# First stage of a two-block transformer kernel: score maxima taken per head and PSUM bank, with another order of work, row layout and prologue

## The edit

The pair of banks is given up for the maximum: `maximum` now has two reductions, each waiting for its own matmul, and a matmul waits only for the reduction of its own bank. The copy of the maxima is a function of its own, `maxima_twice`. The two groups of rows lie together, at 0 and 50, the four rows of the maxima follow at 100, and only 104 of 128 rows are used; `kst` is no longer cleared. Every engine's `step` has another order, written as a plain list. In the prologue x is loaded first, the bias rows wait on a semaphore of their own, and the weights are split one by one between other work.

```diff
-ROW_M = 64 + ROW_D + 2
-ROWS_S = ROW_M
+HALF_ROWS = ROW_D + 2
+ROW_M = 2 * HALF_ROWS
+ROWS_T = ROW_M + 4
...
             def maximum(b, g):
-                dve.wait_ge(s["sc"], 8 * b + g + 1)
-                n = g // QUAD
-                v.tensor_reduce(nm[:, n, :, g % QUAD], PS[0:S, 0:2, 0:SK], AX.X, ALU.max, negate=True).then_inc(s["mx"], 1)
-                if g % QUAD == QUAD - 1:
-                    if b:
-                        dve.wait_ge(s["mT"], 2 * (b - 1) + n + 1)
-                    dve.wait_ge(s["mx"], 8 * b + g + 1)
-                    v.tensor_copy(nmd[:, n], spread(nm[:, n], 2, 2)).then_inc(s["mxd"], 1)
+                for half in range(2):
+                    dve.wait_ge(s["sc"], 2 * (8 * b + g) + half + 1)
+                    v.tensor_reduce(nm[:, g // QUAD, half, g % QUAD:g % QUAD + 1], PS[0:S, half, 0:SK], AX.X, ALU.max, negate=True).then_inc(s["mx"], 1)
+
+            def maxima_twice(b, n):
+                if b:
+                    dve.wait_ge(s["mT"], 2 * (b - 1) + n + 1)
+                dve.wait_ge(s["mx"], 2 * (8 * b + 4 * n + 4))
+                v.tensor_copy(nmd[:, n], spread(nm[:, n], 2, 2)).then_inc(s["mxd"], 1)
...
-                if 8 * b + g:
-                    pe.wait_ge(s["mx"], 8 * b + g)
...
                 for half in range(2):
-                    m = mm(PS[0:S, half, 0:SKP], qst[b % 3][0:ROWS_S, g, S * half:S * half + S], kst[b % 3][0:ROWS_S, g],
-                           start=True, stop=True)
-                m.then_inc(s["sc"], 1)
+                    n = 2 * (8 * b + g) + half
+                    if n >= 2:
+                        pe.wait_ge(s["mx"], n - 1)
+                    mm(PS[0:S, half, 0:SKP], qst[b % 3][0:ROW_M, g, S * half:S * half + S], kst[b % 3][0:ROW_M, g],
+                       start=True, stop=True).then_inc(s["sc"], 1)
...
         @block.sync
             def step(b):
+                on(b + 3, load_x)
+                on(b + 2, load_values)
+                on(b - 1, load_residual)
+                on(b, maxima, 1)
+                on(b - 2, store_x2)
+                on(b + 3, load_ctx)
+                on(b + 2, stack_k, 0)
+                on(b + 2, stack_q)
+                on(b + 2, stack_k, 1)
...
+                on(b + 1, maxima, 0)
+                on(b - 1, store_x1)
...
         @block.vector
             def step(b):
+                on(b + 1, maximum, 0)
+                on(b + 3, stats)
+                on(b + 1, values, 1)
+                on(b + 1, maximum, 1)
+                on(b + 2, q_scaled)
+                on(b - 1, attended)
+                on(b + 1, maximum, 2)
+                on(b, max_low, 1)
+                on(b + 2, k_low, 0)
+                on(b + 1, maximum, 3)
+                on(b + 1, maximum, 4)
+                on(b + 2, k_low, 1)
+                on(b + 3, norm)
+                on(b + 1, maxima_twice, 0)
+                on(b + 1, maximum, 5)
+                on(b - 1, residual_sum)
+                on(b + 1, max_low, 0)
+                on(b + 1, maximum, 6)
+                on(b - 1, x2_norm)
+                on(b + 2, values, 0)
+                on(b + 1, maximum, 7)
+                on(b - 1, x2_low)
+                on(b + 1, maxima_twice, 1)
...
-            v.memset(kst[0][:].bitcast(F32), 0.0).then_inc(s["zeros0"], 1)
+            v.memset(qst[0][0:ROWS_T].bitcast(F32), 0.0).then_inc(s["zeros0"], 1)
...
         @block.tensor
             def step(b):
+                on(b, scores_t, 0)
+                on(b + 2, x_transpose)
+                on(b, scores_t, 1)
+                on(b - 1, weighted, 1)
+                on(b + 1, scores, 1)
+                on(b + 2, q_project)
+                on(b - 1, weighted_transpose)
+                on(b + 1, scores, 2)
+                on(b, scores_t, 2)
+                on(b, max_transpose, 1)
+                on(b, scores_t, 3)
+                on(b + 2, k_project, 0)
+                on(b - 1, attention_transpose)
+                on(b, scores_t, 4)
+                on(b + 1, scores, 3)
+                on(b, scores_t, 5)
+                on(b + 2, k_project, 1)
+                on(b + 1, scores, 4)
+                on(b - 1, output_project)
+                on(b, scores_t, 6)
+                on(b, scores_t, 7)
+                on(b + 1, scores, 5)
+                on(b, weighted, 0)
+                on(b + 1, max_transpose, 0)
+                on(b, scores_t, 8)
+                on(b + 1, scores, 6)
+                on(b + 2, v_project, 0)
+                on(b + 2, v_project, 1)
+                on(b, scores_t, 9)
+                on(b, scores_t, 10)
+                on(b + 1, scores, 7)
+                on(b - 1, x2_transpose)
+                on(b, scores_t, 11)
+                on(b + 2, v_project, 2)
+                on(b + 2, scores, 0)
```

More of the change, by code:

```diff
@@ L35 @@
 RING = 8
-S_AT = (1, 2, 4, 5, 7, 8, 10, 11)
 EPS = 1e-5
@@ L139, in cross_block @@
         s = {n: ctx.enter_context(nc.semaphore("a_" + n)) for n in (
-            "wk_in", "wq_in", "wv_in", "wo_in", "small_in", "w_hi", "w_lo", "d_q", "d_hi", "d_lo", "d_out", "tau", "consts", "keep", "zeros0", "zeros1", "zeros2", "v_ones", "fixed", "blank",
+            "wk_in", "wq_in", "wv_in", "wo_in", "small_in", "bias_in", "w_hi", "w_lo", "d_q", "d_hi", "d_lo", "d_out", "tau", "consts", "keep", "zeros0", "zeros1", "zeros2", "v_ones", "fixed", "blank",
             "vst_in", "v_hi", "v_lo",
@@ L154, in has, with on @@
             return 0 <= b < B
+        def on(b, work, *args):
+            if has(b):
+                work(b, *args)
         @block.sync
@@ L178, in stack_k @@
                     sp.wait_ge(s["st_sc"], UN * (b - 2))
[L179 to L182, removed]
+                elif half == 0:
+                    fixed_rows(b)
                 slot = kst[b % 3]
                 for j, part in enumerate((kh, kl, kh)):
-                    r = 64 * half + DK * j
+                    r = HALF_ROWS * half + DK * j
                     sp.dma_start(slot[r:r + DK].bitcast(F32), part[:, half].bitcast(F32)).then_inc(s[f"k_in{half}"], 16)
-                r = 64 * half + ROW_D
+                r = HALF_ROWS * half + ROW_D
                 sp.dma_start(slot[r:r + 2].bitcast(F32), spread(dscr[0:2, b, :], 1, HALF)).then_inc(s[f"k_in{half}"], 16)
             def fixed_rows(b):
+                sp.wait_ge(s[f"zeros{b}"], 1)
                 sp.dma_start(kst[b][ROW_M:ROW_M + 4].bitcast(F32), spread(dscr[2:6, 0, :], 1, HALF)).then_inc(s["fixed"], 16)
                 for half in range(2):
-                    r = 64 * half + ROW_D
+                    r = HALF_ROWS * half + ROW_D
                     sp.dma_start(qst[b][r:r + 2, :, S * half:S * half + S].bitcast(F32), spread(dscr[2:4, 0, 0:S], 1, HALF)).then_inc(s["fixed"], 16)
@@ L243, in step @@
                         sp.dma_start(*qk_piece(t, dr, i)).then_inc(t["qkw_in"][i], 16)
[L244 to L249, removed]
+                on(b + 1, maxima, 0)
+                on(b - 1, store_x1)
+            load_x(0)
             load_ctx(0)
             sp.dma_start(flat(w_full["wk"]), dr["wk"]).then_inc(s["wk_in"], 16)
-            load_x(0)
-            for o, a in ((d_in, dr["delta"]), (bk[:], dr["bk"]), (bq[:], dr["bq"]), (tau4[:], spread(dr["tau"], 0, 128)),
-                         (bv[:], spread(dr["bv"], 0, 128)), (bo[:], spread(dr["bo"], 0, 128))):
+            for o, a in ((d_in, dr["delta"]), (bk[:], dr["bk"]), (bq[:], dr["bq"]), (tau4[:], spread(dr["tau"], 0, 128))):
                 sp.dma_start(o, a).then_inc(s["small_in"], 16)
-            for n in ("wq", "wv", "wo"):
+            for n in ("wq", "wv"):
                 sp.dma_start(flat(w_full[n]), dr[n]).then_inc(s[n + "_in"], 16)
+            sp.wait_ge(s["v_ones"], 1)
+            sp.dma_start(dscr[2:6, 0, :], vf[0][0:4].rearrange("p c h d -> p (c h d)")[:, 0:SKP]).then_inc(s["d_out"], 16)
+            for o, a in ((bv[:], spread(dr["bv"], 0, 128)), (bo[:], spread(dr["bo"], 0, 128))):
+                sp.dma_start(o, a).then_inc(s["bias_in"], 16)
+            sp.dma_start(flat(w_full["wo"]), dr["wo"]).then_inc(s["wo_in"], 16)
             sp.wait_ge(s["d_hi"], 1)
@@ L262, in _ @@
             sp.dma_start(dscr[1], d_lo.bitcast(F32)).then_inc(s["d_out"], 16)
-            sp.wait_ge(s["v_ones"], 1)
-            sp.dma_start(dscr[2:6, 0, :], vf[0][0:4].rearrange("p c h d -> p (c h d)")[:, 0:SKP]).then_inc(s["d_out"], 16)
             sp.wait_ge(s["d_out"], 48)
@@ L291, in residual @@
                 if b == 0:
-                    pool.wait_ge(s["small_in"], 96)
+                    pool.wait_ge(s["bias_in"], 32)
                 g.tensor_tensor(xb[:], xb[:], bo[0:S, :], ALU.add).then_inc(s["xb"], 1)
@@ L310, in clear @@
             def clear(i):
-                g.memset(kst[i][:].bitcast(F32), 0.0).then_inc(s[f"zeros{i}"], 1)
-                g.memset(qst[i][:].bitcast(F32), 0.0).then_inc(s[f"zeros{i}"], 1)
```

(98 more changed lines are left out.)

## What the kernel has to compute

```python
def xcond(query, key, value, tau, delta, Wq, bq, Wk, bk, Wv, bv, Wo, bo):   # 16 heads of 16
    q = split_heads(query @ Wq.T + bq)
    k = split_heads(key @ Wk.T + bk)
    v = split_heads(value @ Wv.T + bv)
    scores = einsum('bhqd,bhkd->bhqk', q, k)            # 112 queries x 375 keys
    scores = (scores * tau[:, :, None, None] + delta[:, None, None, :]) / sqrt(16)
    x = einsum('bhqk,bhkd->bhqd', softmax(scores), v)
    return merge_heads(x) @ Wo.T + bo
x = x + xcond(layernorm(x), ctx, ctx, tau, delta, ...)
x = x + ffn(layernorm(x), ...)      # second block: stages two and three of the kernel
```

## The kernel as it stood

| | before |
|---|---|
| time, median of 3 runs | 1360.74 us (1359.55 to 1361.03) |
| the profiled execution's own time, and its span | 1359.2 us, 1357.3 us |
| first matmul of the first stage | at 12.86 us |
| last transpose of the first stage, first matmul of the second | at 439.13 us, at 448.01 us |
| TensorE busy in each 30 us from 150 to 360 us | 21.66 to 24.90 us |
| VectorE busy in the same stretches | 18.66 to 21.38 us |
| granted TensorE clock in the same stretches | 0.89 to 0.94 |

### One profiled run, no edit

How to read it: one execution, slowest core, us unless ns; L and a number is a source line. 1 busy time by engine, 2 the same in 40 slices (tenths; PEclk the granted TensorE clock), 3 DMA queues, 4 the chain that set the end, 5 groups by cost and what they waited for, 6 DMA issues and landing times. The chain is left out here.

```text
span 1357.3 us, 24150 instructions
## 1 busy us (share of the span) xinstructions
PE 1170.1 (86%) x7888; PEld 982.7 (72%) x7888; DVE 937.8 (69%) x2148; ACT 471.1 (35%) x1139; POOL 195.5 (14%) x178
## 2 busy tenths in 40 slices
PE   3577777887776699999999999999937999999998
PEld 2466666676654678787878787878726788888887
DVE  5646666666753766666666666666649988898897
ACT  2234344343433323232323232323224344344343
POOL 4212322223221320000000000000035200000000
PEclk9778999888988899999999999999969999999999
DMA  6655666666551310101010101010248466756753
GB/s 128 116 94 123 118 106 134 116 131 114 116 111 53 125 38 10 49 21 37 20 37 21 37 22 36 22 36 22 92 169 286 166 226 227 232 193 224 222 188 116
DMA packets 148161, 147.12 MB, mean 108 GB/s; under 512 B 48364, under 2 KB 143232, under 8 KB 147072
## 3 DMA queue, kind: packets, MB, share of 16 engines
q1 hardware_dynamic: 148096, 146.27, 41.5%
HBM read 106.37 MB, written 15.65 MB: 90 GB/s over the span
## 5 line engine op out<-in xcount | busy, mean ns | idle before, releaser
L1357 PE MATMUL ps<-c_ow,c_wh 128*128 (+1 forms) x896 | 322.0, 403 | 35.8 <-DVE c_wl L1306 35.8
L1054 DVE SCALAR_TENSOR_TENSOR b_vacc<-ps,b_gate,b_vacc 112x128 f32<-112x128 f32 x896 | 246.4, 344 | 129.9 <-ACT b_vacc L955 82.2
L1358 PE MATMUL ps<-c_ow,c_wl 128*128 (+1 forms) x896 | 253.8, 283 | 0.0
L1357 PEld LDWEIGHTS ps<-c_ow,c_wh 128*128 128x128 f32 x896 | 171.4, 191 | 80.6 <-issue 37.9
L1135 PE MATMUL ps<-v_hi,b_x2v 128*112 128x512 f32 x640 | 210.9, 398 | 0.0
L524 DVE TENSOR_REDUCE a_nm<-ps 112x2 f32<-112x750 f32 x128 | 119.8, 936 | 131.3 <-PE ps L655 129.6
L1288 ACT CAST c_wh<-ps 128x512 fp32r<-128x512 f32 x224 | 130.9, 587 | 196.3 <-DVE ps L1312 163.1
L1312 DVE TENSOR_TENSOR ps<-c_cx,c_gb 128x512 f32<-128x512 f32 x224 | 171.0, 786 | 17.3 <-DMA c_gb<-gscr 17.1
L400 ACT ACTIVATE a_pf<-ps 125x448 f32<-125x448 f32 x192 | 101.8, 539 | 213.4 <-PE ps L682 213.0
L1358 PEld LDWEIGHTS ps<-c_ow,c_wl 128*128 128x128 f32 x896 | 172.4, 192 | 0.0
L1306 DVE TENSOR_TENSOR c_wl<-ps,c_wh 128x512 fp32r<-128x512 f32 x224 | 153.6, 688 | 24.0 <-ACT c_wh L1288 15.5
(11 more groups left out here) (154 smaller groups left out, 1736.1 us busy)
## 6 DMA issues: line engine op xcount, KB each, us to landing
c_gb<-gscr SPq DMA_DIRECT2D x56, 1024.0 KB, 5.0
a_kst<-a_kh SPq DMA_DIRECT2D x64, 188.0 KB
cscr<-b_cs SPq DMA_DIRECT2D x32, 224.0 KB, 2.5
c_stage<-in_ow SPq DMA_DIRECT2D x7, 1024.0 KB, 9.2
c_cx<-cscr SPq DMA_DIRECT2D x7, 1024.0 KB, 5.7
a_cst<-in_ctxT SPq DMA_DIRECT2D x16, 376.0 KB, 4.2
a_kst<-a_kl SPq DMA_DIRECT2D x32, 188.0 KB
v_lo_full<-in_vw SPq DMA_DIRECT2D x16, 320.0 KB, 3.6
```

The source lines that it names most:

```text
L1054: ins = v.scalar_tensor_tensor(out=vacc[:, h], in0=PS[0:S, u % 4, k * P:(k + 1) * P], scalar=gate[:, G * odd + h, e:e + 1], in1=vacc[:, h] ...
L1357: mm(PS[:, 4 + 2 * slot + i], wh[q][:, e, r], ow[:, he], start=(first and e == 0), stop=False, skip_group_check=True)
L1358: m = mm(PS[:, 4 + 2 * slot + i, 0:D], wl[q][:, e, r], ow[:, he, 0], start=False, stop=False, skip_group_check=True)
```

## Forecast, written ahead of the run

No engine fills the first stage's 23.5 us step; a chain of hand-overs in program order sets it. Saving 2.2 us a step, 35 us over 16 batches, plus 2 us of prologue, about 37, taken as 34: 1327 us, 1301 to 1357.

## Timing with the edit

The kernel now needs 3.3% more time.

| | before | after |
|---|---|---|
| time, median | 1360.14 us (1358.99 to 1361.03, 4 runs) | 1403.68 us (1401.94 to 1411.97, 4 runs) |
| ratio after to before | | 1.0333, 95% interval 1.0291 to 1.0375 |
| profiled execution's own time, span | 1359.2 us, 1357.3 us | 1402.94 us, 1400.9 us |
| first reduction of the scores, last one (start) | 36.1 us, 413.4 us | 37.8 us, 452.8 us |
| first matmul of the second stage | 448.01 us | 487.62 us |

The change makes the kernel 3.3% slower. Of 43.6 us in the span, 39.6 us arise before the second stage begins: 1.7 us until the first reduction, 37.7 us from the first to the last, nothing behind it. The other 4.0 us lie in stages whose code is the same; between its second stage's first matmul and its end the profiled executions of the seven kernels measured here take 909.2 to 914.1 us, so those 4 us are not read as an effect.

The account below looks back on a forecast made before the run.

Parts of the forecast that it names:

- The allowance: First stage, steady step: 0.9 us taken off for what norms, attention and SyncE's 14 stack issues then expose.
- The first term: First stage: a maximum for each bank removes 1.8 us of TensorE's 2.6 us a step waiting for reductions.
- The price: VectorE, first stage: two half reductions cost 2 x 558 = 1116 ns against 941, 1.4 us more a step.
- The second term: First stage: the new order covers 1.3 us of the 2.0 us a step that transposed scores wait for the maxima's DMA.
- The strongest way against: First stage: next batch's first maxima issue behind all three stacks; with VectorE's extra work the step grows about 1.4 us: 1383 us.
- The prologue: Before the first scores: one tile's clearing dropped, x and Wk loaded first; a gain of 2 us.
- later stages keep their length: Stages after the first: their length stays unchanged; given in taking the sum of about 37 us as 34.

## Looking back

### Why the prediction was wrong

The prediction was 1327 us (1301 to 1357) with 0.80 on faster; the kernel takes 1403.68 us, 3.3% more.

**The main cause.** In each step (one batch's turn through the first stage) TensorE projects the keys of batch b + 2, ScalarE and VectorE split them, and SyncE's queue stacks them by DMA as the rows that the first scores of that batch read. Counted from a step's first transposed scores, the new order moves the two key projections from 0.3 and 5.2 us to 6.4 and 9.0 us, behind the transpose of the maxima, and SyncE now waits for the maxima of batch b before it issues any stack. So the first stack goes out 10 us into the step, where it was 3.6 us, and the store, the context load and all stacks form one burst of 16.5 us in which the DMA engines are full. The next step cannot begin its scores until the burst has ended: 8.2 us of TensorE waiting for the key stack in each step. That makes a closed loop (keys land, scores, maxima transposed and keys projected, stacks issued, burst, keys land) of 26.5 us, where the step was 23.5. With the key projection and the key stacks alone put back to earlier places the kernel took 1353.15 us, 50.5 us less; with 808 KB of a step's loads moved out of the burst it took 1386.04 us.

The Trainium skill says, in "DMA: Bandwidth & Descriptors", section "Anatomy of one DMA — SWDGE (gpsimd) path", that any semaphore wait happens on the issuing sequencer before dispatch, and that the DMA engines just consume their queues. The trace agrees, for DMAs that SyncE issues: SyncE waited 70.7 us for the maxima in nine steps, and the DMA engines' share in such a stretch was 0.05.

**The allowance: 0.9 us a step for all other chains, the stacks of SyncE among them. This is the step that failed.** In its place the chain of the key stacks alone cost 8.2 us of waiting a step and made the step 3.0 us longer. I took the stacks as work that has slack, because in the trace before nobody waits for them in the steady steps. There, the keys were projected at the start of the step and stacked from its fourth microsecond (253.67 us on SyncE's timeline, in a step that starts near 250), with the DMA engines busy for 0.64 of the time from 150 to 360 us. The diff moves the projection behind the transpose of the maxima, and I read this as useful cover for TensorE without asking what the projection feeds. It feeds the longest chain of transfers in the step.

**The first term: waits for the reductions go, 1.8 us a step. Mis-sized, and no gain.** I took the 2.6 us a step that TensorE waited as time on the path. With the split maxima alone in the kernel before, 0.8 us a step of those waits went, VectorE's reductions grew by 1.1 us, and the time did not move (1363.13 against 1363.21 us). Whether the waits lay off the path or the longer reductions took the gain back is not shown. The price was close: 538 ns for one bank, estimated at 558.

**The second term: the new order covers the wait for the maxima's DMA, 1.3 us a step. It did, but with the work that made the keys late.** The wait is that of the seventh group of transposed scores for the second half of the maxima; it fell from 18.8 us in 225 us to less than the view lists, with the key projections now standing in that gap. With the projections and key stacks put back it was 16.0 us again: the cover was gone, and the maxima landed 5.6 us behind their issue, where it was 2.6 us in the kernel before. How much each of the two counts is not separated. (I counted two more score groups as cover; the diff puts one more group of transposed scores there.)

**The strongest way against, 1383 us, named the right queue and the wrong chain.** It said that the first maxima of the next batch are now issued behind all three stacks. They were before, too: issued at 271.12 us, the last stack at 266.56 us. What is new is the reverse: all stacks stand behind the wait for the second maxima, of which the first key stack was free before. And it priced the loop by VectorE's 1.4 us; the loop's length is a burst of 16.5 us plus the 10 us before it. The first maxima do land late in the new kernel, but behind the wait for the keys this does not show: with the first head's scores put back behind other work, the first transposed scores waited 8.5 us a step for them, and the time rose to 1422.58 us.

**The prologue: a gain of 2 us expected, 2 us lost.** The first scores start at 37.18 us instead of 35.15 us, again behind the key stack. That later stages keep their length held within their spread.

**What was right, and how far.** Outside the wait TensorE has almost no gaps: it is busy for 18.2 of the 18.5 us that are left of a step, where it was busy for 18.4 of 23.5 us before. Nothing of that reaches the end, because the step's length is the loop's; and part of it may only be that the other engines catch up while TensorE waits. With the key chain put back, and everything else of the change kept, the step was 23.1 us and the kernel 8 us faster than before (1353.15 against 1361.6 us), not 34. So the gain that the two terms promised was not there either; what sets the step of that kernel stays open.

### What to carry to other kernels

When an order is changed, follow each moved piece to the transfers that it feeds, not only to the engine that it keeps busy: a queue that issues in order and waits for one late result delays everything behind it, and transfers that fitted beside the work then come after it. Waits that are long in a list need not be worth their sum: here a change that shortened them, and made another engine's work longer, left the time where it was. One wait may also hide behind another for the same event, so move the consumer once and see whether a wait of the same size appears elsewhere.

### What the runs showed of the hardware

A full DMA engine is not a fast one. The DMA view of the kernel after over 260.5 to 277 us, cut into 40 slices (busy tenths of the 16 engines, and GB/s):

```profile
DMA  0499998999999999999999999999999997899631
GB/s 9 152 361 197 284 346 303 266 146 106 135 139 131 117 136 113 107 106 104 143 137 160 187 240 152 109 131 168 128 124 161 156 153 158 222 297 237 118 63 46
```

In the early slices, in which the store and the context load run, the engines move up to 361 GB/s; from about 265 to 269.6 us, where the stacks run alone, it is 104 to 160 GB/s at the same busy share. Here, stacking rows from one tile to another fills the engines with far fewer bytes.

TensorE is also slower behind the long wait. From 150 to 360 us the granted clock is 0.81 after and 0.91 before. Right behind the 9.18 us of idle time the pair of scores takes 0.94 us where a later pair takes 0.51 us, and the 48 small matmuls of the weighted sums 2.44 us where they take 1.34 us later in the same step. The granted clock is 0.51 from 250.45 to 255 us and 1.00 in the 2 us behind that: the lower of the two levels, 1.2 GHz, and then 2.4 GHz. All nine waits for the keys from 150 to 400 us are followed by such a pair of 0.94 us. A shorter wait did the same: in the kernel with the keys put back earlier, TensorE stood idle for 2.30 us before 264.16 us, the granted clock was 0.50 from there to 269.5 us, and the 48 matmuls took 2.44 us.
